# A pair's group statistics in a two-network image kernel: three channel tiles summed across the slot boundary, mean and shift beside the second gather

### What does this kernel compute?

```python
def _gn(v, G=32, eps=1e-05):                      # mean and variance of 8 channels x 1024 positions
    return (g - m) / sqrt(s + eps)

def L0(x):                                        # EM attention
    x = conv1_w @ x + conv1_b                     # 1x1, 256 -> 256
    m = mu                                        # 256 x 32 bases
    for _ in range(3):
        z = softmax(x_t @ m, axis=2)
        z_ = z / (EPS + z.sum(axis=1))
        m = l2norm(x @ z_)
    out = conv2_w @ relu(m @ z.T)
    return out * inv + (bn_beta - bn_mean * inv)

def L1(x):                                        # non-local block, without softmax
    y = (theta(x).T @ phi(x) / N) @ g(x).T
    return bn(w_w @ y + w_b) + x

x = x + L0(_gn(x))
x = x + L1(_gn(x))
```

### Which lines change?

The sums of tiles 0 and 1 of the next pair are taken at the end of the slot ahead, that of tile 2 at the opening of the pair's own slot, that of tile 3 ahead of `exps(t, 1)`. `average_x` stands before the second `gather` on TensorE, `group_x` and `affine_x` around `mean_mass` and `mean_v` on VectorE, and three of the four `norm_x` stand ahead of `pg_hi` 1 and 2 and so ahead of `rsqrt(t, 1)` on ScalarE. The load of the next pair is issued before the transposes. The counting semaphore of the sums of squares is split from that of the normalised tiles (`act_sq`).

```diff
@@ -225,7 +225,8 @@
         vec_gn1 = steps("vec_gn1", GN_GROUP + ["gscale", "gshift"])
         pool_gn1 = steps("pool_gn1", ["rstd", "xl0", "xl1", "xl2", "xl3"])
         act_sum = steps("act_sum", [f"sum{k}" for k in range(PC)])
-        act_gn1 = steps("act_gn1", [f"sumsq{k}" for k in range(PC)] + [f"xs{k}" for k in range(PC)])
+        act_sq = steps("act_sq", [f"sumsq{k}" for k in range(PC)])
+        act_gn1 = steps("act_gn1", [f"xs{k}" for k in range(PC)])
         act_xh = steps("act_xh", [f"xh{k}" for k in range(PC)])
         pe_gn1 = steps("pe_gn1", ["avg"])
 
@@ -354,17 +355,17 @@
                     store(t * PAIR - 5, 1, 1)
                 if lp:
                     store(t * PAIR - 4, 0, 0)
+                if more:
+
+                    sp.wait_ge(*act_gn1(t + 1, "xs3"))
+                    if not exists(t):
+                        sp.wait_ge(*vec_w(0, "xs3"))
+                    load(t + 2)
+                if lp:
                     store(t * PAIR - 4, 0, 1)
                 if gn:
                     turn_x(t + 1, 0)
                     turn_x(t + 1, 1)
-                if more:
-
-                    sp.wait_ge(*act_gn1(t + 1, "xs3"))
-                    if not exists(t):
-
-                        sp.wait_ge(*vec_w(0, "xs3"))
-                    load(t + 2)
                 if em:
                     residual(t, 1, cv)
                 if lp:
@@ -493,8 +494,10 @@
 
                 if k:
                     act.wait_ge(*act_sum(g - 1, f"sum{k - 1}"))
-                elif exists(g - 2):
-                    act.wait_ge(*act_sum(g - 2, f"sum{PC - 1}"))
+                else:
+                    act.wait_ge(*pe_gn1(g - 1, "avg"))
+                    if exists(g - 2):
+                        act.wait_ge(*act_sum(g - 2, f"sum{PC - 1}"))
                 nc.scalar.activation(junk[:, 0, :], x[:, k, :], ACT.Identity,
                                      accum_out=sum1[:, k, 0:1]).then_inc(act_sum.sem, 1)
 
@@ -502,11 +505,11 @@
 
                 act.wait_ge(x_loaded[k // CT], (g + 1) * 16)
                 if k:
-                    act.wait_ge(*act_gn1(g, f"sumsq{k - 1}"))
+                    act.wait_ge(*act_sq(g, f"sumsq{k - 1}"))
                 elif exists(g - 1):
-                    act.wait_ge(*act_gn1(g - 1, f"sumsq{PC - 1}"))
+                    act.wait_ge(*act_sq(g - 1, f"sumsq{PC - 1}"))
                 nc.scalar.activation(junk[:, 1, :], x[:, k, :], ACT.Square,
-                                     accum_out=sum1[:, k, 1:2]).then_inc(act_gn1.sem, 1)
+                                     accum_out=sum1[:, k, 1:2]).then_inc(act_sq.sem, 1)
 
             def norm_x(g, k, n=N):
 
@@ -546,6 +549,9 @@
                     nc.scalar.activation(colf[:, :, :], colf[:, :, :], ACT.Sqrt).then_inc(act_w.sem, 1)
 
                     nc.scalar.preload_act_table_set("natural_log_exp_and_others")
+                if gn and not first:
+                    sum_x(g, 2)
+                    sumsq_x(g, 2)
                 if lq:
                     finish(q, 1, t - 3, 3, 6 if em else 2)
                 if lp and not cv:
@@ -571,29 +577,24 @@
                 if cv and em:
                     rec_hi(a, 2)
                     rec_hi(a, 3)
-                if gn:
-                    if not first:
-                        sum_x(g, 0)
-                    sumsq_x(g, 0)
+                if first:
+                    for k in range(PC):
+                        sumsq_x(g, k)
+                if gn and not first:
+                    sum_x(g, 3)
+                    sumsq_x(g, 3)
                 if em:
                     exps(t, 1, act_em)
+                    z_hi(t, 1, act_em)
+                if lp:
+                    pg_hi(p, 0)
                 if gn and not first:
-                    sum_x(g, 1)
-                if em:
-                    z_hi(t, 1, act_em)
-                if lp:
-                    pg_hi(p, 0)
-                if gn:
-                    sumsq_x(g, 1)
-                    if not first:
-                        sum_x(g, 2)
-                    sumsq_x(g, 2)
+                    norm_x(g, 0)
+                    norm_x(g, 1)
                 if lp:
                     pg_hi(p, 1)
-                if gn:
-                    if not first:
-                        sum_x(g, 3)
-                    sumsq_x(g, 3)
+                if gn and not first:
+                    norm_x(g, 2)
                 if lp:
                     pg_hi(p, 2)
                 if em:
@@ -607,15 +608,12 @@
                         norm_x(g, k, FIRST)
                         x_hi(g, k, FIRST)
                 if gn and not first:
-                    norm_x(g, 0)
+                    norm_x(g, 3)
                 if lp:
                     pg_hi(p, 3)
                 if lp and not cv:
                     finish(a - 2, 0, t - 2, 2)
                     finish(a - 2, 0, t - 2, 3, 2)
-                if gn and not first:
-                    norm_x(g, 1)
-                    norm_x(g, 2)
                 if cv:
                     rec_hi(b, 0)
                     rec_hi(b, 1)
@@ -633,7 +631,6 @@
                     rec_hi(b, 3)
                 if gn and not first:
                     x_hi(g, 1)
-                    norm_x(g, 3)
                     x_hi(g, 2)
                     x_hi(g, 3)
                 if em:
@@ -673,6 +670,10 @@
                     finish(p, 1, t - 2, 2)
                 if lp and not cv:
                     finish(p, 1, t - 2, 3, 2)
+                if t + 2 < B // PAIR:
+                    for k in range(2):
+                        sum_x(g + 1, k)
+                        sumsq_x(g + 1, k)
                 if cv:
                     norm_x1(b, 1, 0)
 
@@ -1090,6 +1091,8 @@
                     stats_x1(0, 0, 1)
                 if em:
                     soft_lo(t, 1)
+                if gn:
+                    group_x(g)
                 if second:
                     batch_norms()
                 if third:
@@ -1099,16 +1102,14 @@
                 if em:
                     mean_mass(t, 1)
                     mean_v(t, 1)
-                if em:
-                    square_u(t, 1)
-                if lp:
-                    pg_lo(p, 1)
-                if gn:
-                    group_x(g)
-                if em:
-                    normalise(t, 1)
                 if gn:
                     affine_x(g)
+                if em:
+                    square_u(t, 1)
+                if lp:
+                    pg_lo(p, 1)
+                if em:
+                    normalise(t, 1)
                 if cv:
                     stats_x1(0, 1, 1)
                 if lp:
@@ -1395,7 +1396,7 @@
 
             def average_x(g):
 
-                pe.wait_ge(*act_gn1(g, "sumsq3"))
+                pe.wait_ge(*act_sq(g, "sumsq3"))
                 if exists(g - 1):
                     pe.wait_ge(*act_sum(g - 1, "sum3"))
                 else:
@@ -1536,18 +1537,18 @@
                 if lp:
 
                     phi_g(p, 1, 0, vec_cv(a, "rl2") if cv else None)
-                if em:
-                    gather(t, 1)
-                if lp:
-                    phi_g(p, 1, 1, vec_cv(a, "rl3") if cv else None)
-                if em:
-                    apply_w1(t, 1)
-                if lp:
-                    phi_g(p, 1, 2, None)
-                if em:
-                    square_norms(t, 1)
                 if gn:
                     average_x(g)
+                if em:
+                    gather(t, 1)
+                if lp:
+                    phi_g(p, 1, 1, vec_cv(a, "rl3") if cv else None)
+                if em:
+                    apply_w1(t, 1)
+                if lp:
+                    phi_g(p, 1, 2, None)
+                if em:
+                    square_norms(t, 1)
                 if cv:
                     conv2(a, 3, None)
                 if lp and cv:
```

More of the change, by code:

```diff
@@ L356, in slot @@
                     store(t * PAIR - 4, 0, 0)
-                    store(t * PAIR - 4, 0, 1)
-                if gn:
-                    turn_x(t + 1, 0)
-                    turn_x(t + 1, 1)
                 if more:
@@ L367, in slot @@
                     load(t + 2)
+                if lp:
+                    store(t * PAIR - 4, 0, 1)
+                if gn:
+                    turn_x(t + 1, 0)
+                    turn_x(t + 1, 1)
                 if em:
@@ L1101, in slot @@
                     mean_v(t, 1)
+                if gn:
+                    affine_x(g)
                 if em:
@@ L1105, in slot @@
                     pg_lo(p, 1)
-                if gn:
-                    group_x(g)
                 if em:
                     normalise(t, 1)
-                if gn:
-                    affine_x(g)
                 if cv:
@@ L1538, in slot @@
                     phi_g(p, 1, 0, vec_cv(a, "rl2") if cv else None)
+                if gn:
+                    average_x(g)
                 if em:
@@ L1548, in slot @@
```

(2 more changed lines are left out.)

### What does the profiler show before the change?

One profiled execution on the slowest core, in us unless ns is written; L12 is line 12 of the kernel. 1 busy time (PEld: TensorE's weight loads), 2 busy tenths in 40 slices (PEclk: granted clock), 3 DMA queues, 4 the chain that ended last, 5 costly groups with the idle time before them and its releaser, 6 DMA issues. The chain is left out here.

```text
span 666.9 us, 19337 instructions
## 1 busy us (share of the span) xinstructions
PE 537.2 (81%) x8202; PEld 381.2 (57%) x8202; DVE 512.1 (77%) x1369; ACT 373.1 (56%) x564; POOL 158.3 (24%) x99
## 2 busy tenths in 40 slices
PE   0253657688999799989998898989997999889876
PEld 0143545366576567656766666666765676545543
DVE  5657758867878887888789788979788878867632
ACT  4415626652677567754885387637865433555242
POOL 0500500260205220431135021612052200221120
PEclk9976658797999999998999899999999999899889
DMA  6570290184018800790049303960185004211012
GB/s 262 91 227 1 41 276 3 65 132 186 2 37 182 258 3 1 203 301 6 3 160 217 132 2 105 176 229 2 23 228 132 2 2 159 74 54 64 31 65 95
DMA packets 80246, 70.63 MB, mean 106 GB/s; under 512 B 67616, under 2 KB 67616, under 8 KB 80032
## 3 DMA queue, kind: packets, MB, share of 16 engines
q1 hardware_dynamic: 80160, 69.39, 37.4%
HBM read 35.83 MB, written 16.78 MB: 79 GB/s over the span
## 5 line engine op out<-in xcount | busy, mean ns | idle before, releaser
L410 POOL TENSOR_TENSOR x_l<-x,x_h 128x1024 f16<-128x1024 f32 x32 | 68.9, 2155 | 87.6 <-ACT x_h L537 86.3
L428 POOL TENSOR_TENSOR x_l<-xs,x_h 128x1024 f16<-128x1024 f32 (+1 forms) x32 | 69.0, 2169 | 77.2 <-ACT x_h L524 77.2
L529 ACT ACTIVATE x<-x,gshift,gscale 128x1024 f32<-128x1024 f32 x32 | 39.6, 1238 | 53.8 <-DVE gshift L863 53.8
L997 DVE SCALAR_TENSOR_TENSOR pg_l<-ps,pg_h 128x512 f16<-128x512 f32 x64 | 43.7, 684 | 32.2 <-ACT pg_h L477 32.2
L477 ACT ACTIVATE pg_h<-ps 128x512 f16<-128x512 f32 x64 | 37.6, 597 | 50.1 <-PE ps L1232 50.1
L1226 PE MATMUL ps<-wpg_h,x_h 128*128 128x256 f16 x256 | 62.3, 282 | 0.0
L1226 PE MATMUL ps<-wpg_l,x_h 128*128 128x256 f16 x256 | 62.1, 281 | 0.0
L1226 PE MATMUL ps<-x_h,a_h 128*128 128x512 f16 x128 | 49.3, 385 | 6.0 <-DVE a_h L1020 5.9
L404 POOL TENSOR_TENSOR rstd<-gv,minus_half 128x2 f32<-128x2 f32 x16 | 11.1, 696 | 168.3 <-DVE gv L827 168.3
L1226 PE MATMUL ps<-mp_h,x_h 128*128 128x32 f16 x768 | 42.1, 179 | 10.5 <-ACT x_h L524 8.9
L1226 PEld LDWEIGHTS ps<-mp_h,x_h 128*128 128x128 f16 x768 | 40.5, 97 | 15.5 <-ACT x_h L524 9.0
(11 more groups left out here) (228 smaller groups left out, 1515.3 us busy)
## 6 DMA issues: line engine op xcount, KB each, us to landing
image<-x_dram SPq DMA_DIRECT2D x16, 1024.0 KB, 7.2
xres<-x_dram SPq DMA_DIRECT2D x16, 1024.0 KB, 8.1
out_dram<-pack SPq DMA_DIRECT2D x16, 512.0 KB, 6.5
out_dram<-ob SPq DMA_DIRECT2D x16, 512.0 KB, 5.2
pack<-pack_dram SPq DMA_DIRECT2D x1, 1280.0 KB, 11.7
pack<-pack_dram SPq DMA_DIRECT2D x1, 939.0 KB, 4.9
xt_h<-x_h SPq DMA_TRANSPOSE x16, 5.5
xt_l<-x_l SPq DMA_TRANSPOSE x16, 5.3
```

Of the source, the lines that this page charges most:

```text
L410: nc.gpsimd.tensor_tensor(x1l[:, i, ct, :], x1[:, i, ct, :], x1h[:, i, ct, :], ALU.subtract).then_inc(pool_gn2.sem, 1)
L428: nc.gpsimd.tensor_tensor(xl[:, k, 0:n], xs[:, k, 0:n], xh[:, k, 0:n], ALU.subtract).then_inc(pool_gn1.sem, 1)
L529: nc.scalar.activation(x1[:, i, ct, :], x1[:, i, ct, :], ACT.Identity, bias=gshift2[:, ct:ct + 1], scale=gscale2[:, ct:ct + 1]).then_inc(a ...
L997: nc.vector.scalar_tensor_tensor(pl[:, 2 * j:2 * j + 2, :].rearrange("p t c -> p (t c)"), ps[:, 4 + j % 2, :], S_PHI / (S_XN * S_W), ph[:, ...
```

### How long did it take before?

| | us |
|---|---|
| median of three runs (lowest, highest) | 669.43 (664.61, 670.17) |
| the profiled execution, its span | 668.72, 666.9 |
| TensorE (PE) busy | 537.2 (81%) |
| VectorE (DVE) busy | 512.1 (77%) |
| ScalarE (ACT) busy | 373.1 (56%) |
| GpSimd (POOL) busy | 158.3 (24%) |

### What happened to the run time?

Slower: a run takes 2.2% more time than it did.

The changed kernel took 682.93 us (median; 679.91 to 685.72) against 669.08 (664.61 to 670.17): ratio 1.0219, 95% interval 1.0154 to 1.0284, 13.9 us slower. The profiled execution took 683.68 us with a span of 681.9, 15.0 more than before.

The account below looks back on a forecast made before the run. The prediction took TensorE as close to full in the steady slots, otherwise waiting on the EM chain through VectorE and ScalarE. It summed 669.4 + 8 (seven slots) + 3 (start) = 680 us, range 670 to 688.

Parts of the forecast that it names:

- three tiles and two pg_hi hold the root: ScalarE, steady slot: tiles of 1.24 us each and pg_hi of 0.6 move the root from 332.26 to about 333.6.
- the waits that had been named: Steady slot: VectorE's normalise waits for the root, the result tile for finish; next_bases and logits move 1.0 to 1.3 us.
- 8 us on seven slots: Slots with the new order: each later by 1.0 to 1.3 us, 7 to 9 us in all, say 8.
- the averaging wait of 0.49 us: TensorE, averaging matmul: the change takes this wait away, but that time was no limit.
- the time of the sums that move to the slot boundary: ScalarE, slot boundary: four sums per slot fit where 4.73 us were empty, at no cost; that time was no limit.
- 3 us, between 1 and 8, on the load ahead of the transposes: Start of the kernel: 2 MB go ahead of the transposes that the first gather waits for, 3 us slower.
- The rival to the other side: Root not held, averaging wait and idle time gained (0.9 us in seven slots), start loses nothing: 664 us; no separate chance given.

Follow-up runs that it names:

- the start put back: The changed kernel with the load of the second pair behind the first pair's transposes and that pair's sums in slot 0 behind rsqrt(0, 0): 677.40 us.

### Why was the prediction right in direction and size, and where its terms were off?

The main cause of the measured 13.9 us (669.08 to 682.93, ratio 1.0219) is the order on ScalarE: three normalised tiles, which wait for the group's shift, stand ahead of the square root in the EM chain. With the four tiles put behind the root and nothing else changed the kernel took 671.89 us, 11.0 less. The second cause is the load of the second pair, issued ahead of the first pair's transposes: that alone, put into the kernel before, cost 5.0 us (668.71 to 673.66), and taken out of the changed kernel it gave 5.5.

- The prediction said that the shift comes only behind mean_v and that three tiles and two pg_hi hold the root, 1.3 us late in a steady slot. The trace has it: ScalarE waits 3.90 us for the shift, and the root comes 4.96 us behind the last row of mean_v in place of 3.93. VectorE's normalise waits 1.41 us behind it, and TensorE 1.79 us for the finish whose bank it needs, the waits that had been named. With the tiles behind the root TensorE's wait is gone; of VectorE's 1.25 us stay. That ScalarE keeps to its program's order is what makes it so: the first pg_hi behind the tiles began 0.6 us after the end of mean_v before (329.21 and 328.62) and 2.6 us after it in the changed kernel (343.88 and 341.29), when two tiles were written, though the matmuls that it reads had ended at 341.84. The Trainium skill, Perfetto Trace Analysis, section Tensor Engine Instruction (MATMUL, LD_WEIGHTS), calls VectorE, ScalarE and GpSimd strict FIFO. The trace agrees for ScalarE in these rows.
- It put 8 us on seven slots, 1.0 to 1.3 in each. From the second to the third round of logits the seven slots take 8.5 us more than before: 0.9 to 1.2 in the five steady ones (2 to 6) and 1.9 in each of the first two (0 and 1).
- It said that the averaging wait of 0.49 us that goes, and the time of the sums that move to the slot boundary, were no limit, so that nothing would be gained. For the wait this held: the matmuls of the square norms start 12.0 us after the bias matmul of the second round of logits in both kernels, and the load of the next bases' weights, behind the averaging, waited 0.50 us for VectorE anyway. For the sums it missed. In the kernel before, tile 3's sums, which ran to 331.88, and one pg_hi stood ahead of the root, whose norms were through TensorE at 331.44; the root started 1.38 us after those norms' first matmul. With the tiles behind the root it is 0.70, and VectorE's normalise starts 0.63 us after the root in place of 0.78, as the group's four short rows no longer stand between. Together these are the 0.8 us by which second to third round falls from 19.95 to 19.14 in a steady slot. The last slot of the kernel before, in which no next pair has sums, shows the same 0.69 and 0.63, and 19.15 for the step. This is read from rows; no run moved the sums alone. In the changed kernel the late root hid this gain, so the order costs 11.0 us, not 8, against what the rest of the change would have given.
- It said that the sums moved into ScalarE's idle time at the slot boundary cost nothing. In the steady slots this held (0.57 us of idle time are left there, and from first to second round they take 31.6 to 31.9 us, before 31.7 to 32.9). In slot 1 it failed: three tiles of sums, 6.2 us, run there without a gap, hold rec_hi and the root of the opening round, and the step to the second round grew from 20.48 to 23.36 us. With two of these tiles moved into earlier waits, on top of the tiles behind the root and the load behind the transposes, the step fell from 23.23 to 21.25; the time fell from 665.66 to 662.00, which is more than the step explains.
- It put 3 us, between 1 and 8, on the load ahead of the transposes. The term was too small, though inside its bounds: the second half of the first gather came 5.1 us later (36.88 to 42.00), and the time 5.0 higher (2.8 to 5.8) with the load ahead as the only edit to the kernel before. It had been guessed, with no row for transposes and load on the DMA engines at once: between 25 and 30 us the changed kernel moved 362 GB/s there, the kernel before 120, and the first transpose held the queue for 7.05 us in place of 1.97. The Trainium skill, DMA: Bandwidth & Descriptors, section Where 436 GB/s comes from, puts the HBM limit of one core near 358 GB/s. The mean of 362 lies close to it, but the trace does not show it as a limit: between 27 and 29 us the changed kernel moved 403 GB/s. What the transposes did meanwhile shows in the packets. Those under 512 bytes are taken to be theirs, as 8364 of 9129 packets were so between 20 and 45 us, where four transposes and three loads were issued. Only 20 of 525 packets between 24 and 30.5 us were that small, against 1972 of 2026 between 30 and 34. So the first transpose moved next to nothing until the load was nearly in.
- The total, 680 for a measured 682.93, came out this close in part by luck: a start that was 2 us too small and a slot 1 that was left out (2.9) stood against steps elsewhere that were 2.5 us shorter than before, for which no cause is shown. The rival to the other side, 0.9 us gained in each of seven slots, is 663 us by its own terms, not 664; 0.8 us are there in the five steady slots once the tiles stand behind the root, mostly through the earlier root and not through the averaging wait.

The windows of the changed kernel and of the kernel before (stretch; busy time and count of PE, PEld, DVE, ACT and POOL; granted clock; DMA share; GB/s) show the DMA in that stretch:

```profile
25.00:30.00 5.00, 2.38 (x68) 1.90 (x64) 0.76 (x2) 0.00 (x0) 3.39 (x3) 1.00 0.95 362
```

```profile
25.00:30.00 5.00, 2.50 (x79) 2.12 (x75) 1.00 (x1) 0.00 (x0) 3.67 (x3) 1.00 0.65 120
```

### What carries over to other kernels?

Work that is moved earlier on an engine with a fixed order must be placed by when its input is ready, not by when its engine is idle: here the tiles took the place that the sums had left, their shift came only at its end (3.90 us of idle time), and all that stood behind them waited too. Put such work behind the step that a chain waits for (682.93 to 671.89); what the change took away from ahead of that step then shows as a gain, here 0.8 us in a steady slot, and with the start and slot 1 mended too the kernel took 662.00 against 668.24 before. Look at the first slots by themselves: where few other stages run, what was free in the steady slots was not, and a 2 MB load that nobody needed yet took 5 us from the transposes that the first gather was waiting for.

### What did the runs show of the hardware?

A DMA transpose issued right behind a 2 MB load held the issuing queue for 7.05 us (6.96 with the load ahead alone), where the first one without it took 1.97 and with the start put back 1.93; the wait is in the issue, and does not show as a longer row on any compute engine. While the load ran, packets under 512 bytes, taken to be the transpose's, hardly moved (20 of 525 between 24 and 30.5 us).
